# Gathered edge units: the bias b2 is added in place in PSUM, and the message reads its weights there

### What does this kernel compute?

```python
for l in range(L):                                    # L = 6
    W = ssp(edge_attr @ mlp_w1[l] + mlp_b1[l]) @ mlp_w2[l] + mlp_b2[l]   # ssp: softplus - log 2
    W = W * C[:, None]                                # C: cosine cutoff by edge length
    xf = h @ conv_w1[l]
    msg = xf[src] * W
    agg = jax.ops.segment_sum(msg, dst, num_segments=N)
    x2 = agg @ conv_w2[l] + conv_b2[l]
    h = h + (ssp(x2) @ lin_w[l] + lin_b[l])
return _layernorm(x + h)
```

### Which lines change?

For gathered units `bias_w` writes its sum back into `p_w` in PSUM, and `message` reads its first operand from there; sorted units still use `w_edge` in SBUF. The second matmul, which overwrites `p_w` two units later, now waits for `msg_done` and not for `w_biased`, in all units.

```diff
+            def weights_of(s, u):
+                return w_edge[s] if is_sorted(u) else p_w[s]
+
             def near():
                 def bias_w(m, p, u):
                     dve.wait_ge(msg_done, freed(m, p, u, 2))
                     dve.wait_ge(w_done, done(m, p, u))
+                    s = turn(p, u)
                     nc.vector.tensor_tensor(
-                        w_edge[turn(p, u)][:, :].rearrange("p (t f) -> p t f", f=P),
-                        p_w[turn(p, u)][:, :].rearrange("p (t f) -> p t f", f=P),
+                        weights_of(s, u)[:, :].rearrange("p (t f) -> p t f", f=P),
+                        p_w[s][:, :].rearrange("p (t f) -> p t f", f=P),
                         b2_all[:, bass.ds(2 * m + p, 1), :].to_broadcast([P, UNIT_TILES, P]), ALU.add).then_inc(w_biased, 1)
...
                         x = xg[g % XG_BUFS]
-                    nc.vector.tensor_tensor(msg[turn(p, u)][:, :], w_edge[turn(p, u)][:, :], x[:, :], ALU.mult
-                                            ).then_inc(msg_done, 1)
+                    s = turn(p, u)
+                    nc.vector.tensor_tensor(msg[s][:, :], weights_of(s, u)[:, :], x[:, :], ALU.mult).then_inc(msg_done, 1)
...
                 def edge_w(m, p, u):
                     s = turn(p, u)
-                    pe.wait_ge(w_biased, freed(m, p, u, 2))
+                    pe.wait_ge(msg_done, freed(m, p, u, 2))
                     pe.wait_ge(ssp_done, done(m, p, u))
```

### Where does the old version spend its time?

One profiled execution on the slowest core, in us unless ns is written; L12 is line 12 of the kernel. 1 busy time (PEld: TensorE's weight loads), 2 busy tenths in 40 slices (PEclk: granted clock), 3 DMA queues, 4 the chain that ended last, 5 costly groups with the idle time before them and its releaser, 6 DMA issues. The chain is left out here.

```text
span 7361.9 us, 212613 instructions
## 1 busy us (share of the span) xinstructions
PE 6438.8 (87%) x75033; PEld 5016.8 (68%) x75033; DVE 5135.6 (70%) x9045; ACT 4376.7 (59%) x7015; POOL 5239.4 (71%) x5304
## 2 busy tenths in 40 slices
PE   2333349999989999989999999999899999999997
PEld 1222227777767777767777777777677777777775
DVE  7666647777767777767777677777677777677776
ACT  1222226666656666656666666666566666566664
POOL 5555647777767777767777677777677777677774
PEclk7555559999999999999999999999999999999998
DMA  6888877777767777767777677777677777677776
GB/s 187 240 243 253 254 219 213 210 212 213 209 181 211 211 207 212 205 187 209 212 213 207 187 207 211 211 214 206 183 212 210 213 209 206 188 211 211 211 209 181
DMA packets 1065069, 1543.90 MB, mean 210 GB/s; under 512 B 255000, under 2 KB 599820, under 8 KB 1063700
## 3 DMA queue, kind: packets, MB, share of 16 engines
q1 hardware_dynamic: 844054, 1143.49, 50.8%
q0 software_dynamic: 169216, 340.01, 19.4%
q10 hardware_dynamic: 50750, 46.60, 2.0%
HBM read 1316.58 MB, written 215.52 MB: 208 GB/s over the span
## 5 line engine op out<-in xcount | busy, mean ns | idle before, releaser
L777 POOL DMA_INDIRECT xg<-xf_rows,src_all x4392 | 4313.2, 982 | 1541.3 <-issue 1387.9
L1447 PEld LDWEIGHTS p_w<-w_sb,ssp 128*128 128x128 f32 x16176 | 2132.9, 192 | 978.8 <-issue 880.6
L854 ACT ACTIVATE x_act<-p_lin 128x512 f32<-128x512 f32 x2024 | 1208.1, 597 | 1733.5 <-PE p_lin L1438 1715.3
L1438 PE MATMUL p_lin<-attr_sb,w_sb 101*128 101x512 f32 x4048 | 2170.9, 618 | 71.4 <-DVE ssp L1184 33.9
L1447 PE MATMUL p_w<-w_sb,ssp 128*128 128x128 f32 x16176 | 2140.8, 275 | 0.0
L1175 DVE TENSOR_TENSOR w_edge<-p_w,b_all 128x512 f32<-128x512 f32 x2022 | 1390.8, 688 | 634.4 <-PE p_w L1447 560.7
L858 ACT ACTIVATE x_act<-x_act,half_col 128x512 f32<-128x512 f32 x2024 | 1461.4, 722 | 71.1 <-issue 5.5
L1184 DVE SCALAR_TENSOR_TENSOR ssp<-p_lin,x_act 128x512 f32<-128x512 f32 x2023 | 1386.2, 685 | 28.5 <-ACT x_act L858 25.1
L856 ACT ACTIVATE x_act<-x_act 128x512 f32<-128x512 f32 x2024 | 1276.6, 631 | 64.7
L1483 PE MATMUL p_win<-slot_hot,msg 128*128 128x168 f32 x7392 | 1217.2, 308 | 44.6 <-DVE msg L1198 43.2
L1483 PEld LDWEIGHTS p_win<-slot_hot,msg 128*128 128x128 f32 x7392 | 1076.9, 191 | 48.8 <-issue 47.2
(11 more groups left out here) (147 smaller groups left out, 2266.7 us busy)
## 6 DMA issues: line engine op xcount, KB each, us to landing
slot_hot<-slot_hots SPq DMA_DIRECT2D x928, 336.0 KB
attr_sb<-attr_t SPq DMA_DIRECT2D x1101, 200.0 KB
attr_sb<-slot_attr SPq DMA_DIRECT2D x927, 200.0 KB
pick<-slot_pick SPq DMA_DIRECT2D x844, 125.0 KB
onehot<-near_hot SPq DMA_DIRECT2D x1102, 64.0 KB
xg<-xf_rows,src_all POOLq DMA_INDIRECT x4392
slot_hots<-hots_new SPq DMA_DIRECT2D x154, 336.0 KB, 9.1
slot_rows<-zeros SPq DMA_DIRECT2D x56, 572.0 KB, 7.5
```

Source lines behind the costliest of these rows:

```text
L777: nc.gpsimd.indirect_dma_start(out=xg[g % XG_BUFS][:, t * P:(t + 1) * P], out_offset=None, in_=xf_rows[p], in_offset=bass.IndirectOffsetOn ...
L854: nc.scalar.activation(x_act[s][:, :], p_lin[s][:, :], ACT.Abs).then_inc(abs_done, 1)
L1438: nc.tensor.matmul(p_lin[s][:, :], w1[w], attr_sb[j][0:lin_rows, :], start=True, stop=True).then_inc(lin_done, 1)
L1447: mm = nc.tensor.matmul(p_w[s][:, cols], ssp[s][:, cols], w2[p], start=True, stop=True)
```

### What were the times without the change?

| what | value |
| --- | --- |
| median of 3 runs | 7354.97 us (7354.49 to 7362.11) |
| the profiled execution | 7363.66 us, span 7361.9 us |
| busy: PE, VectorE, ScalarE, GpSimd | 6438.8, 5135.6, 4376.7, 5239.4 us |
| b2 add (L1175), all units | x2022, 688 ns each |
| message of gathered units (L1198, `w_edge,xg`) | x1182, 693 ns each |
| message of sorted units (L1198, `w_edge,p_xg`) | x840, 687 ns each |
| wait of a layer's first gather for the stored node rows | 26.88 us at 2116 us; 25.3 us in the next layer |
| gathers: shortest, median, longest | 938, 944, 1462 ns |
| granted PE clock | 0.9 or more of full speed from slice 7 of 40 on |

### What did the forecast say?

GpSimd's gather stream sets the pace, PE close behind. Gathers save 30 us per layer, PE allows 18; six layers give 108 us, taken as 115 for a higher clock: 7240 us, between 7175 and 7315.

### Did it help?

The edit saved 1.0% of the run time.

The changed kernel took 7290.58 us (median of 4, 7260.65 to 7297.63) against 7358.54 us before: ratio 0.9897, 95% interval 0.9866 to 0.9928. Timed once more beside two of the experiments it took 7275.87 us against 7358.63 us, ratio 0.989 (0.9874 to 0.9907). So it is about 1% faster, 68 to 83 us. The forecast was 7240 us: its direction is right and both medians lie in its range, but the gain is 59 to 72% of the 115 us or so that it expected.

What follows compares the result with a forecast made beforehand.

Steps and rivals of the forecast that it cites:

- the 115 us or so: Whole kernel: 18 us saved in each of six layers, 108 us, taken as 115 us for a slightly higher clock.
- the new wait never binds: Second matmul of unit u: PE's scatter of unit u-2 has already waited for that message, so no cost.
- the place of the message's input, not the add, matters: Gathers starting inside a message with two SBUF inputs took 1.45 us, inside the PSUM-reading bias add 0.94 us.
- the gather stream set the pace before: GpSimd's gathers fill about 1010 us of each 1040 us layer, waiting for new node rows the rest; PE close behind.
- The gathers' saving: GpSimd stream: if all gathers take 0.944 us, 183 us less in all, 30 us per layer.
- the size of TensorE's limit: Each layer: 1005 us of PE work plus 17 us idle at its boundary, 1022 us against 1040, 18 us saved.
- a higher clock: Whole kernel: fewer stalls leave the clock a little higher, raising the saving from 108 to 115 us.
- TensorE takes the rest: Each layer: PE does not allow all of the gathers' 30 us saving, only 18 us.
- The feared cost of adding in place: VectorE's add in one PSUM bank takes twice the time, 0.69 us more per gathered unit; then about 7450 us; slower with 0.04.

### Why the direction was right and the size too large

The main cause of the 1% is GpSimd's gather stream. Before the change, a VectorE message multiplied two SBUF tiles (`w_edge` and `xg`). An indirect DMA (a gather) that GpSimd began during it took up to 1.46 us instead of 0.94, and ended 0.81 to 0.83 us after the message. 498 gathers were lengthened past 1.0 us this way. With the weights read from PSUM no gather beside the message was, and the 4728 gathers together fell from 4646.4 to 4471.8 us. The Trainium skill, "SBUF — State Buffer", section "Who interferes with whom", states a rule that fits: a VectorE instruction with two SBUF inputs contends with a GpSimd instruction that reads SBUF, and one with at most one SBUF input (outside the two-port modes) does not. This case's traces agree: 498 of 677 gathers are long beside the SBUF + SBUF message, none of 1099 beside the add of the bias b2 and none of 503 beside the sorted units' message, which each read PSUM and one SBUF tile. In this kernel a gather takes its row numbers from an SBUF tile (`src_all` or `spill_src`); that this read is what waits was not tested.

- **That the new wait never binds** was right. The second matmul now waits for the message of two units back, but TensorE's scatter of that unit waits for the same message earlier in its order. The kernel before with only this wait moved took 7363.79 us against 7359.23, ratio 1.000 (0.999 to 1.001).
- **That the place of the message's input, not the add, matters** was right. With the add writing SBUF again and only the message reading PSUM, the kernel took 7276.88 us, ratio 0.9887 (0.987 to 0.9904). With the add in PSUM but the message fed from two SBUF tiles it took 7361.62 us, ratio 0.9998 (0.9986 to 1.001), with gathers at 983 ns again.
- **That the gather stream set the pace before** was right: GpSimd waited about 26 us at each layer's start for the new node rows, and 23 us in the whole run for messages. Leaving a third of the pick's matmuls out of the kernel before took 162.7 us off TensorE's busy time but only 47 us off the kernel, and the gathers were 44.5 us shorter.
- **The gathers' saving**, put at 183 us, measured 174.6 us. The difference is what collisions are left: 27 gathers over 1.0 us beside two operations of the node work that still read two SBUF tiles, and 4 just behind such an operation.
- **The step that missed is the size of TensorE's limit.** The forecast put a layer at 1005 us of TensorE work and 17 us of idle time, and took 7 us more off the whole for a higher clock, some 1021 us per layer. In the changed kernel's trace the four whole layers take 1023.6 us each: 1001.6 us of work and 22.0 us of idle time. The idle time was taken 5 us too low. The 17 us was read from one 100 us stretch at a layer's boundary; in such stretches the changed kernel's TensorE idles 15 to 16 us, and in the rest of the layer 6 to 7 us more. The clock brought more than forecast, not less: in these four layers TensorE's granted clock was at the lower of its two levels (1.2 GHz) for 68 us in place of 119, and the same matmuls took 1001.6 us of a layer in place of 1007.2. (That is 22 us in the four layers, near half of the 51 us less at 1.2 GHz.) A layer is thus 16.5 us shorter and not 19, which is 15 us of the 32 to 47 us by which the timed gain fell short of the 115.
- **That TensorE takes the rest** was right in kind. With the same third of the pick's matmuls left out of the changed kernel it took 7191.8 us, 84 us less than the changed kernel's 7275.87 and 167 us below the kernel before, and GpSimd's wait at a layer's start fell from about 40 to about 26 us. TensorE's busy time had fallen by 162.7 us; the kernel followed it only for 84 us, until the gather stream was the pace again.
- **The feared cost of adding in place** (twice the time, and about 7450 us) did not come: 698 ns with both the read and the write in the same PSUM bank, against 688 ns into SBUF, 12 us in all on an engine that is not the pace. The price put on this rival did not add up either: a fifth of its 816 us is 163 us, which gives about 7518 us and not 7450.

One part stays open: how much of the gain the timed medians show. From the first gather to the end, the two traces of the changed kernel are 90 and 92 us shorter than the one of the kernel before (6198.1 and 6196.2 us in place of 6288.2): 66 us of the 90 in the four middle layers and 24, not 33, in the first and the last. The medians are only 68 and 83 us apart. Both traces are of the fastest execution of their four. Ahead of the first gather lies the preparation, where no changed instruction runs. It took 1073.6 us in the trace of the kernel before, 1060.8 and 1065.5 us in those of the changed kernel, and up to 1079.0 us in those of the other variants, so a part of the differences between executions lies there. Why it differs, and why three of the changed kernel's first four executions took 27 to 37 us more than the traced one, no trace shows.

### What carries over to other kernels?

Where GpSimd's instructions set the pace, look in the timeline at which VectorE instruction each long one begins in: if it reads two SBUF tiles, feed one of its inputs from PSUM, where the value often already lies, even though the VectorE instruction itself gets no shorter. Price the gain by the other engine's stream and then by the next engine in line: here the gathers became 175 us shorter, TensorE let 68 to 92 us of that through, and with less TensorE work nearly all of it came. To find the next engine's limit, add up its busy and idle time over whole layers, not over one short stretch.

### What did the runs show of the hardware?

- The lengthening is a hold, not a slowdown. In all four kernels whose gathered message reads two SBUF tiles (the kernel before, the one with only the wait moved, the one whose message multiplies the gathered rows by b2, the kernel before with less TensorE work) every long gather beside it ended 0.81 to 0.84 us after it, while the message kept its mean of 693 to 696 ns.
- It matters which of the two begins first. In the trace of the kernel before, all 499 gathers that began 0.05 to 0.50 us after the start of such a message took over 1.0 us; none of the 117 that began up to 0.2 us ahead of it did. The other way round little is held: 60 such messages that began within 0.1 us after a gather's start took 698 ns in the mean and 723 at most, those that began later in a gather 692.
- An elementwise add of 128x512 float32 that reads and writes the same PSUM bank took 698 ns, 10 ns more than the one that writes SBUF.
- The cost of such a hold depends on phase: leaving out TensorE work of the sorted units, which have no gathers, changed the number of long gathers beside the message from 498 to 415 and the mean of the 4392 near gathers from 982 to 974 ns.
